# A two-block vision transformer on eight cores: first input in thirds, first norm in two wide operations, a direct power for a late norm, late second layers in halves, two sums on GpSimd, new order

## The diff under test

- The first pair's input comes in three loads instead of two, and the first two of its six projection steps stand earlier in TensorE's list, after 13 fillers instead of 21, with 6 fillers behind them.
- The norm ahead of attention is applied by two operations over all four groups (a subtraction, and a multiplication that writes each row twice) instead of four.
- The second of two norms in a row ("4") gets its variance term from var*(1+eps)+eps*eps in one operation instead of a reciprocal, a multiplication and an addition; its power no longer comes behind that of norm "3", and its multiplication reads the centred tile. The multiplication of norm "3" moves from VectorE to GpSimd, ahead of the sum there.
- The router's two matmuls per group become one, of twice the columns, and VectorE adds the two parts.
- For pairs 2 and 3 the second layers of l2 and l3 are split in two halves, the first of which waits for the first gelu only.
- All five lists have a new order. Early fillers stay 28 in number, late ones go from 36 to 25; behind the last output matmul 10 become 2.

```diff
-STATS = {"a": 3, "m": 3, "3": 6, "5": 3, "6": 3}
+STATS = {"a": 3, "m": 3, "3": 4, "5": 3, "6": 3}
...
-        wg_hi, wg_lo = sb("wg_hi", [128, EXPERTS], F32R), sb("wg_lo", [128, EXPERTS], F32R)
+        wg_parts = sb("wg_parts", [128, 2 * EXPERTS], F32R)
...
-                q0, q1, loaded = ((0, 4, S["x_first"]), (4, PX_STEPS, x_ld[0]))[part] if j == 0 else (0, PX_STEPS, x_ld[j % 2])
+                thirds = ((0, 2, S["x_first"]), (2, 4, S["x_second"]), (4, PX_STEPS, x_ld[0]))
+                q0, q1, loaded = thirds[part] if j == 0 else (0, PX_STEPS, x_ld[j % 2])
...
-            def rstd_again(j):
+            def rstd_4(j):
+
+                pool.wait_ge(S["stat_3"], STATS["3"] * j + 3)
+                nc.gpsimd.tensor_tensor(rstd["4"][j][:, :], ve["4"][j][:, :], half[:, :], ALU.pow).then_inc(S["pow_4"], 1)
+
+            def rstd_3(j):
 
                 pool.wait_ge(S["stat_3"], STATS["3"] * (j + 1))
-                nc.gpsimd.tensor_tensor(rstd["4"][j][:, :], ve["4"][j][:, :], half[:, :], ALU.pow).then_inc(S["pow_4"], 1)
+                nc.gpsimd.tensor_tensor(rstd["3"][j][:, :], ve["3"][j][:, :], half[:, :], ALU.pow).then_inc(S["pow_3"], 1)
 
             def norm_apply(j, n):
...
-                pool.wait_ge(S["ln_3"], LN["3"] * (j + 1))
+                pool.wait_ge(S["pow_3"], j + 1)
+                pool.wait_ge(S["ln_4"], j + 1)
+                nc.gpsimd.tensor_tensor(x3[j][:, :, :], x3[j][:, :, :],
+                                        rstd["3"][j][:, :].unsqueeze(2).to_broadcast([CH, G, C]),
+                                        ALU.mult).then_inc(S["ln_3"], 1)
+                pool.wait_ge(S["ln_3"], j + 1)
                 nc.gpsimd.tensor_tensor(x3b[j][:, :, :], x3[j][:, :, :],
                                         bo_b[:, :].unsqueeze(1).to_broadcast([CH, G, C]),
...
+                if j == 0 and q0 == 2:
+                    pe.wait_ge(S["x_second"], 16)
...
-                    o = bank[4][0:CH, PAIR + g * EXPERTS:PAIR + (g + 1) * EXPERTS]
-                    mm(o, x_in[j][:, g_cols(g)], wg_hi[:, :], start=True, stop=False)
-                    last = mm(o, x_in[j][:, g_cols(g)], wg_lo[:, :], start=False, stop=True)
+                    last = mm(bank[4][0:CH, PAIR + g * 2 * EXPERTS:PAIR + (g + 1) * 2 * EXPERTS], x_in[j][:, g_cols(g)],
+                              wg_parts[:, :])
...
-                                  start=(k == 0 and j < SUMMED), stop=(k == 1 and (j < SUMMED or g == G - 1)))
+                                  start=(k == 0), stop=(k == 1))
                 last.then_inc(S[ready], 1)
+
+            def mlp_half(j, k, gelu, w, ready):
+
+                pe.wait_ge(S[gelu], 2 * j + k + 1)
+                for g in range(G):
+                    last = mm(chain[j][0:CH, g * C:(g + 1) * C], hid_m[j][:, k, g_cols(g)], w[:, k, :],
+                              start=False, stop=(k == 1 and g == G - 1))
+                if k == 1:
+                    last.then_inc(S[ready], 1)
+
+            def l2_half(j, k):
+
+                mlp_half(j, k, "l2_gelu", m2_w, "l2_out")
+
+            def l3_half(j, k):
+
+                pe.wait_ge(S["l3_wis"], j + 1)
+                mlp_half(j, k, "l3_gelu", f2_w, "l3_out")
...
-                    (unread, 0), (unread, 0), (unread, 0), (unread, 0), (unread, 0), (unread, 0), (unread, 0), (unread, 0),
-                    (unread, 0), (unread, 0), (unread, 0), (unread, 0), (unread, 0), (tok_part, 0, 0, 2),
-                    (tok_part, 0, 2, 4), (tok_part, 0, 4, 6), (unread, 0), (h0_turn, 0), (setup_a,), (unread, 0),
-                    (unread, 0), (unread, 0), (unread, 0), (unread, 0), (setup_biases,), (turn_a, 0), (setup_wqk,),
-                    (g_mm, 0, 0), (v_mm, 0), (unread, 0), (g_mm, 0, 1), (setup_kqv,), (scores, 0, 0), (scores, 0, 1),
-                    (tok_part, 1, 0, 2), (tok_part, 1, 2, 4), (tok_part, 1, 4, 6), (scores, 0, 2), (setup_u, 0),
-                    (turn_probs, 0, 0, 0), (turn_probs, 0, 0, 1), (h0_turn, 1), (setup_u, 1), (scores, 0, 3),
-                    (turn_probs, 0, 0, 2), (scores, 0, 4), (turn_probs, 0, 0, 3), (turn_probs, 0, 1, 0), (setup_u, 2),
...
-                    (l3_wi, 1), (turn_l3, 2), (l2_in, 3, 0), (l2_in, 3, 1), (base_sum, 3), (l3_in, 1, 0), (l2_out, 3),
-                    (l3_w, 2), (l3_in, 1, 1), (l3_in, 2, 0), (unread, 1), (l3_wi, 2), (l3_out, 1), (turn_l3, 3),
-                    (l3_in, 2, 1), (unread, 1), (bias_sum, 2), (l3_w, 3), (l3_in, 3, 0), (l3_in, 3, 1), (l3_wi, 3),
-                    (l3_out, 2), (bias_sum, 3), (l3_out, 3), (unread, 1), (unread, 1), (unread, 1), (unread, 1),
-                    (unread, 1), (unread, 1), (unread, 1), (unread, 1), (unread, 1), (unread, 1),
...
+                    (unread, 0), (unread, 0), (unread, 0), (unread, 0), (unread, 0), (tok_part, 0, 0, 2), (unread, 0),
+                    (unread, 0), (unread, 0), (unread, 0), (unread, 0), (unread, 0), (tok_part, 0, 2, 4),
+                    (tok_part, 0, 4, 6), (unread, 0), (h0_turn, 0), (unread, 0), (unread, 0), (unread, 0), (unread, 0),
+                    (unread, 0), (setup_a,), (setup_biases,), (unread, 0), (unread, 0), (turn_a, 0), (unread, 0),
+                    (setup_wqk,), (g_mm, 0, 0), (v_mm, 0), (setup_kqv,), (g_mm, 0, 1), (tok_part, 1, 0, 2), (setup_u, 0),
+                    (scores, 0, 0), (scores, 0, 1), (tok_part, 1, 2, 4), (tok_part, 1, 4, 6), (setup_u, 1),
+                    (turn_probs, 0, 0, 0), (turn_probs, 0, 0, 1), (scores, 0, 2), (scores, 0, 3), (setup_u, 2),
+                    (turn_probs, 0, 0, 2), (h0_turn, 1), (turn_probs, 0, 0, 3), (setup_u, 3), (scores, 0, 4),
+                    (turn_probs, 0, 1, 0), (turn_probs, 0, 1, 1), (weigh_v, 0, 0), (scores, 0, 5), (turn_a, 1),
...
+                    (l1_qm, 3), (base_sum, 2), (l2_half, 2, 0), (l1_mt, 3), (l2_half, 2, 1), (unread, 1), (l1_attn, 3),
+                    (l3_in, 0, 1), (unread, 1), (l3_w, 1), (unread, 1), (l3_wi, 1), (l3_out, 0), (turn_l2, 3),
+                    (l3_in, 1, 0), (unread, 1), (unread, 1), (turn_l3, 2), (l2_in, 3, 0), (l2_in, 3, 1), (base_sum, 3),
+                    (unread, 1), (l2_half, 3, 0), (l2_half, 3, 1), (unread, 1), (unread, 1), (l3_w, 2), (l3_in, 1, 1),
+                    (l3_in, 2, 0), (l3_in, 2, 1), (l3_wi, 2), (l3_out, 1), (turn_l3, 3), (bias_sum, 2), (unread, 1),
+                    (l3_half, 2, 0), (l3_w, 3), (l3_in, 3, 0), (l3_half, 2, 1), (l3_wi, 3), (l3_in, 3, 1), (bias_sum, 3),
+                    (l3_half, 3, 0), (unread, 1), (l3_half, 3, 1), (unread, 1), (unread, 1),
             ):
...
-                act.wait_ge(S["gate_link"], GATE_LINKS * j + 3)
+                act.wait_ge(S["gate_link"], GATE_LINKS * j + 4)
...
+                if n == "3":
+                    L.mark(V.tensor_scalar(ve["4"][j][:, :], var, 1.0 + EPS, EPS * EPS, ALU.mult, ALU.add))
                 L.mark(V.tensor_scalar(ve[n][j][:, :], var, EPS, None, ALU.add))
-                if n == "3":
-
-                    L.wait()
-                    L.link(V.reciprocal(ve["4"][j][:, :], ve[n][j][:, :]))
-                    L.link(tt(ve["4"][j][:, :], ve["4"][j][:, :], var, ALU.mult))
-                    L.mark(V.tensor_scalar(ve["4"][j][:, :], ve["4"][j][:, :], EPS, None, ALU.add))
                 L.end()
...
-                ln_apply("a", j, tokens_0, lambda g: y_a[:, g, :, :], "xt_ready", j)
+                dve.wait_ge(S["pow_a"], j + 1)
+                at_least(dve, S["xt_ready"], j)
+                tt(y_0[:, :, :], bank[0][0:CH, 256:512].rearrange("p (g c) -> p g c", g=G),
+                   mv["a"][j][:, :, 0:1].to_broadcast([CH, G, C]), ALU.subtract).then_inc(S["centred_a"], 1)
+                dve.wait_ge(S["centred_a"], j + 1)
+                tt(y_a[:, :, :, :], y_0[:, :, :].unsqueeze(2).to_broadcast([CH, G, 2, C]),
+                   rstd["a"][j][:, :].unsqueeze(2).unsqueeze(3).to_broadcast([CH, G, 2, C]), ALU.mult).then_inc(S["ln_a"], 1)
...
-                L.link(tt(gs[:, :, :], bank[4][0:CH, PAIR:PAIR + 32].rearrange("p (g e) -> p g e", g=G),
-                          bg_b[:, :].unsqueeze(1).to_broadcast([CH, G, EXPERTS]), ALU.add))
+                parts = bank[4][0:CH, PAIR:PAIR + 64].rearrange("p (g k e) -> p g k e", g=G, k=2)
+                L.link(tt(gs[:, :, :], parts[:, :, 0], bg_b[:, :].unsqueeze(1).to_broadcast([CH, G, EXPERTS]), ALU.add))
+                L.link(tt(gs[:, :, :], parts[:, :, 1], gs[:, :, :], ALU.add))
...
-                    dve.wait_ge(S["ln_3"], LN["3"] * (j + 1))
+                    dve.wait_ge(S["centred_3"], j + 1)
                     tt(n3[j][:, :, 0:C], x3[j][:, :, :], rstd["4"][j][:, :].unsqueeze(2).to_broadcast([CH, G, C]),
                        ALU.mult).then_inc(S["ln_4"], 1)
                 elif n == "3":
-                    ln_wide(n, j, h[:, j], x3[j][:, :, :])
+                    tt(x3[j][:, :, :], h[:, j], mv[n][j][:, :, 0:1].to_broadcast([CH, G, C]),
```

(80 more changed lines are left out.)

257 lines of the change are left out of this document (91 added, 166 removed).

## The computation

```python
h = patches(x) @ W + b                       # 64 images, 196 tokens, 64 channels
h = h + attention(layernorm(h))              # 8 heads over one key and value
h = h + experts(layernorm(h))                # 8 experts, hidden 256, top 2 weighted
# block L1, called on layernorm(h), added to h:
x3  = layernorm(h)                           # norm "3"
n   = layernorm(x3) * g1 + b1                # norm "4": a norm of a norm
q, k, v = softmax(xm@Wq), softmax_tokens(xm@Wk), xm@Wv     # xm = n @ Wx + bx
fx  = (q @ (k.T @ v)) @ Wo + bo + x3
h   = h + gelu(layernorm(fx) @ W1 + c1) @ W2 + c2 + fx     # norm "5"
# block L1_ffn, called on layernorm(h) (norm "6"), added to h:
w   = y @ wr + br                            # y = layernorm(h)
out = h + y + top_half(w) * (gelu_tanh(y @ f1 + e1) @ f2 + e2)
```

## Where the time went without the edit

| what | value |
|---|---|
| time, median of 3 | 251.06 us |
| the profiled execution's own time | 249.49 us |
| its span on the slowest core | 247.7 us |
| TensorE busy | 243.0 us (98%) |
| VectorE busy | 174.0 us (70%) |
| ScalarE busy | 151.3 us (61%) |
| GpSimd busy | 64.3 us (26%) |
| GpSimd power of 98x4 (norms a, m, 3 to 6) | about 1.01 us each |
| chain that ended last, by engine | PE 83%, DVE 9%, issue 3%, ACT 2%, POOL 2% |
| first filler on TensorE starts at | 1.31 us |
| last store is issued from | 239.52 us (three stores merged, 5.87 us) |

### One profiled run, no edit

The page is one execution under the profiler, slowest core; times in us unless marked ns, Lnnn a source line. Parts: engine busy times, 40 slices in busy tenths (PEclk is TensorE's granted clock), DMA queues, the critical chain, the costliest instruction groups (busy, mean ns, idle before and its releaser), DMA issues.

```text
span 247.7 us, 5373 instructions; the slowest of 8 cores (245.2 to 247.7 us)
## 1 busy us (share of the span) xinstructions
PE 243.0 (98%) x1884; PEld 178.9 (72%) x1884; DVE 174.0 (70%) x597; ACT 151.3 (61%) x462; POOL 64.3 (26%) x92
## 2 busy tenths in 40 slices
PE   7999999999999999999999999999999999999999
PEld 7975775776666666765765767676679559889778
DVE  0051694699588689897791847779976869877964
ACT  2003767769687677967628457663758753882850
POOL 5010010010041000087003333524225444334440
PEclk9997999999999999999999999999999999999999
DMA  6950190117813522113517614050050000000001
GB/s 142 296 177 0 44 367 7 43 49 203 294 43 77 147 71 86 41 44 89 141 34 166 130 35 99 3 130 4 1 134 0 0 3 1 0 3 0 16 22 32
DMA packets 12683, 19.66 MB, mean 79 GB/s; under 512 B 2472, under 2 KB 9808, under 8 KB 12144
## 3 DMA queue, kind: packets, MB, share of 16 engines
q1 hardware_dynamic: 12656, 19.31, 27.8%
HBM read 15.25 MB, written 4.06 MB: 78 GB/s over the span
## 4 chain that ended last, share of the span: by engine, by line
PE 83%; DVE 9%; issue 3%; ACT 2%; POOL 2%; DVEq 0%; ACTq 0%; POOLq 0%
PE bank L534 66%; PE bank L674 10%; PE bank L622 3%; PE bank L698 3%; ACT prob L1047 1%; DVE x_px L1523 1%; DVE x_in L1236 1%; DVE st L1317 1%; POOL rstd L435 1%; DVE pack_experts L1236 1%; ACT g_sb L1067 1%; DVE mv L1320 1%; PE bank L808 1%; DVE y_a L1341 1%; DVE n L1236 1%
## 5 line engine op out<-in xcount | busy, mean ns | idle before, releaser
L1047 ACT ACTIVATE prob<-bank,nmax 98x196 f32<-98x196 f32 x128 | 52.8, 434 | 13.9 <-DVE nmax L1366 11.9
L1366 DVE TENSOR_REDUCE nmax<-bank 98x2 f32<-98x392 f32 x64 | 33.4, 555 | 10.4 <-PE bank L534 10.3
L674 PE MATMUL bank<-pack_tok,prob 98*98 98x98 f32 x256 | 29.2, 252 | 0.2
L674 PEld LDWEIGHTS bank<-pack_tok,prob 98*98 98x98 f32 x256 | 22.1, 127 | 9.6 <-issue 7.0
L1047 ACT ACTIVATION_READ_ACCUMULATOR prob<-bank,nmax 98x1 f32 x128 | 27.7, 216 | 0.0
L534 PE MATMUL bank<-x_a,g_sb 64*98 64x196 f32 x256 | 27.1, 340 | 0.3 <-ACT g_sb L1067 0.2
L534 PE MATMUL bank<-x_in,w_hi 128*128 128x392 f32 x64 | 24.9, 389 | 0.1
L534 PEld LDWEIGHTS bank<-x_a,g_sb 64*98 64x98 f32 x256 | 19.5, 161 | 7.2 <-issue 5.8
L534 PE MATMUL bank<-prob_t,v_tok 98*64 98x392 f32 x128 | 24.4, 500 | 0.2
L435 POOL TENSOR_TENSOR rstd<-ve,pack_attn 98x4 f32<-98x4 f32 x12 | 12.1, 1014 | 38.2 <-DVE ve L1323 38.2
L534 PE MATMUL bank<-x_in,w_lo 128*128 128x392 f32 x64 | 21.7, 340 | 0.0
(11 more groups left out here) (213 smaller groups left out, 506.4 us busy)
## 6 DMA issues: line engine op xcount, KB each, us to landing
x_px<-in_x_dram SPq DMA_DIRECT2D x3, 1176.0 KB, 10.5
ctx_scratch<-ctx_sb SPq DMA_DIRECT2D x16, 196.0 KB
ctx_r<-ctx_scratch SPq DMA_DIRECT2D x8, 392.0 KB, 4.2
x_px<-comb_scratch SPq DMA_DIRECT2D x4, 392.0 KB, 5.9
g_sb<-comb_scratch SPq DMA_DIRECT2D x4, 392.0 KB, 5.3
pack_experts<-in_experts_dram SPq DMA_DIRECT2D x1, 1536.0 KB, 8.7
x_px<-in_x_dram SPq DMA_DIRECT2D x1, 784.0 KB, 7.3
pack_setup<-in_setup_dram SPq DMA_DIRECT2D x1, 645.0 KB, 10.9
```

Of the source, the lines that this page charges most:

```text
L674: last = nc.tensor.transpose(bank[PT_BANK[t % 2]][0:CH, q * CH:(q + 1) * CH], p[:, 4 * hh + q, tc * CH:(tc + 1) * CH], ident[0:CH, 0:CH])
L1047: last = nc.scalar.activation(prob[c][0:CH, n * TOK:(n + 1) * TOK], bank[b][0:CH, i * TOK:(i + 1) * TOK], ACT.Exp, bias=nmax[c][:, n:n + 1 ...
L1366: V.tensor_reduce(nmax[c][:, n:n + 3:2], bank[slot_banks("q", j, s // 2)[k % 2]][0:CH, 0:PAIR].rearrange("p (n t) -> p n t", n=2), AX_X, A ...
```

## A guess before measuring

TensorE was taken as busy nearly throughout, so savings count only in the head or the last pair's chain. Terms 1 + 1.1 + 1 = 3.1 us plus 0.9 gave 251.06 - 4.0 = 247.1 us, range 243.3 to 250.5.

## On the chip

Faster: a run takes 4.3% less time than it did.

The changed kernel takes 240.31 us (median of 4 runs, 240.0 to 240.67), the kernel before 251.04 us (249.38 to 252.65). The ratio is 0.957, with a 95% interval of 0.951 to 0.964: 10.7 us less. The prediction was 247.1 us with a range of 243.3 to 250.5. The profiled execution of the changed kernel took 240.62 us. In a few executions of some of these programs the cores of one or both dies ran at a far lower clock and the time was 8 to 11% longer; medians and counts of cores here leave these out.

A forecast was written before the change was run, and what follows sets the result against it.

The forecast's parts named there:

- For pairs 0 to 2 this is covered by expert matmuls: Late stage, norm 4: waiting for one power instead of two takes 1.1 us off pair 3's chain only; earlier pairs hide it.
- VectorE's freed work and the order: 0.9 us: Whole kernel: 0.9 us added to the 3.1 us sum for work freed on VectorE and the new order.
- The router's joined matmuls are tiny: Between head and last pair: joining the router's matmuls leaves TensorE's real work about the same.
- The head: 1 us: Kernel start: two fillers go, 0.9 us, and the norm takes 1.2 us instead of 1.37; together about 1 us.
- Half a second layer: 1 us: After the last gelu in l2 and l3: half of 1.52 us comes off each, up to 1.5 us, 1 counted.
- The fillers behind the last matmul cost nothing: Kernel end: fillers behind the last output matmul run beside the final store, so dropping them gives nothing.
- The other side: GpSimd's two more operations per pair delay a power or expert sum, attention waits open: 252 us; slower by over 2%, chance 0.05.

## Review

### Why the prediction had the direction right and the size wrong

**The main cause.** The time fell from 251.04 to 240.31 us. On cores that kept the full TensorE clock, counted from TensorE's turn of the first tokens near 13 us to the core's end ("from the first turn on"), it fell by 8.2 us (232.6 to 224.4), and most of that is one thing: VectorE's list is held up less by norms 3 and 4 of every pair (one power to wait for, three small operations in one, one product moved to GpSimd), and the new order puts the next work of TensorE and VectorE where it is then ready. With these two norms made as before, and all else as changed, 5.3 of the 8.2 us are lost (229.7 us). With the new operations in the old order only 1.6 us are gained (231.0), and with the new order and the old operations 0.8 (231.8). Which places of the new order matter was not tried. The remaining 2.5 us of the 10.7 are mostly the clock, below.

**"For pairs 0 to 2 this is covered by expert matmuls."** This step failed, and it was the costly one. The prediction took one power of 1.02 us off the last pair's chain alone, 1.1 us, because TensorE was shown as busy in the expert stage. With GpSimd's power of norm 3 put ahead of that of norm 4 again, the changed kernel lost 3.5 us (227.9 against 224.4), about 0.5 us in the first pair and 0.9 to 1.1 in each of the others, and VectorE's wait for the power rose by 3.4 us, from 1.1 to 4.5 us over four pairs. The expert stage of the changed kernel is 5.1 us shorter (67.8 against 72.9 us). A list with no slack hands each pair's wait to all that follows.

**"VectorE's freed work and the order: 0.9 us."** Mis-sized. With the product of norm 3 on VectorE again the kernel lost 3.5 us as well, though norm 4 was ready as soon as before; 1.7 us of it are the product's own time and 1.6 us waits for the power of norm 3. So, as far as these two runs go, it is the time of VectorE's list that counts, and not the path to norm 4 that the prediction followed. The two losses overlap: together with the small operations they make 5.3 us. The order is worth 0.8 us without the new operations and 6.6 us with them (231.0 to 224.4). The Trainium skill's page "GPSIMD Engine Reference" (section 4.1, Engine selection) advises VectorE for elementwise products and calls GpSimd about 2x slower at operations with two inputs. The trace shows 0.61 us on GpSimd against 0.43 on VectorE for this one, 1.4x, and here the slower engine was still the right place, since GpSimd had the time and VectorE had not.

**"The router's joined matmuls are tiny."** Wrong by about 1 us: with two matmuls per group again the kernel took 241.25 us. In the trace eight matmuls of 8 columns took 0.77 us and four of 16 columns 0.43. The number of matmuls was the cost there, not their columns.

**"The head: 1 us."** Wrong as it was argued. The turn behind the projection starts only 0.1 us sooner in the median core (13.2 against 13.3 us), and from there to the experts it is 114.8 against 114.9 us. What the head gained is the clock. In the kernel before most cores were granted half the clock, 1.2 in place of 2.4 GHz, for 3.4 us from about 20 us on; that costs such a core 1.5 us (234.0 against 232.6 from the first turn on), and in the median execution the slowest of the eight cores has two such stretches. Three more fillers near 18 us in the kernel before, and nothing else, took the half clock away on all 80 core spans and brought the time from 251.05 to 249.24 us although they cost 0.8 us themselves. The Trainium skill's page "TensorE: Matmul & The Clock Gate" (section "What's actually happening") says that a monitor sets the share of clock pulses by how busy TensorE has been; this run agrees. By this run the clock is worth 1.8 + 0.8 = 2.6 us in the kernel before, and 10.7 - 8.2 = 2.5 us of the whole gain are left for it. The new order alone took the half clock from 20 us but had it near 170 us, so the changed kernel needs its operations too to be free of it. The clock row of 0.5 stood in the trace before the change, and the prediction did not read it.

**"Half a second layer: 1 us."** Right at full clock: with whole second layers the kernel was 0.9 us longer there by the spans, 1.2 us from the first turn on. Its time was 2.8 us longer, because the half clock came back near 213 us, behind 0.6 us in which TensorE was idle where a half layer had stood.

**"The fillers behind the last matmul cost nothing."** Nearly. On a core at full clock the kernel before ends 2.6 us after VectorE's last sum (242.7 to 245.3 us), with TensorE still on fillers at 245.1 us; the changed kernel ends 2.2 us after it (235.7 to 237.9 us), with TensorE done at 235.4 us. That is 0.4 us. It was read from the traces and not tried alone.

**The other side.** The way to a slower kernel, GpSimd as a new wait, did not come up: TensorE's list of waits shows none for GpSimd, and the kernel is shorter in both stages where its added operations stand. There is also only one such operation per pair, the product of norm 3 (GpSimd's instructions go from 92 to 96); the sum behind it was GpSimd's already, so the "two sums on GpSimd" of the title and the two operations of the prediction are one.

### What to carry to other kernels

Before a saving is called covered, put the cost back into the tuned kernel and look: in a list with no slack a wait of 1 us per tile was worth 3.5 us of 4, while a high busy share of TensorE had said that it was free. Then put the same cost at another place of that engine's list: here it cost as much where norm 4 was not late, and so it was the engine's time and not the path. Judge a new operation together with the order made for it; here each alone was worth 0.8 and 1.6 us and both 8.2. Read each core's granted clock first: on several cores the slowest sets the time, a stretch of half clock costs 1.5 us here, and a few fillers, or real work cut in halves, are cheap against it. And compare cores from a point behind the head, since those that kept the clock may be those that were ahead.

### What the runs showed of the hardware

- The half clock came in stretches of one length, 3.4 us, or two in a row (6.8 us), in every trace in which it was seen, but where the execution ended first. One cost a core of the kernel before 1.5 us (234.0 against 232.6 us from the first turn on); core spans with a mean clock of 0.980 point to three in an execution.
- It strikes some cores of one execution and not others, with the same program: 160 of 248 core spans of the kernel before. The spread of its times (249.2 to 252.7 us) has this source; the changed kernel, without it, spreads by 0.7 us.
- TensorE's busy share did not foretell it: from 10 to 20 us of the kernel before it was 9.8 of 10 us on core 7, which then had the half clock, and 9.8 of 10 us on core 0, which kept the full one. What set them apart in the trace was how early they were: in the kernel before the two spared cores began the projection at 9.9 us, the six others at 10.3 to 10.8. With the new operations in the old order three cores at 9.8 to 10.0 us were spared, four at 10.3 to 11.1 were not, and one at 11.3 was again. This is read from two traces; no run tried it.
- The head's fillers are the source of that spread: on core 7 of the kernel before 8 records fit into 3 to 5 us and 14 into 7 to 9 us, and the faster pace set in at another time on each core (42 records in 8.6 to 9.6 us), though the granted clock reads 1.00 there throughout.
